# Linear attention with k and v of a token group in one product, and a top-2 expert router fed with raw rows

## The diff under test

In the linear attention the loop over k and v is dropped: one matmul takes both, as a moving operand of twice as many columns. In the expert layer the router now works on the rows before their norm: `x2` is turned two tiles at a time, ScalarE copies the result to the new tile `XR`, and the logits are multiplied by the reciprocal root (`st[:, 3]`) afterwards. The copy of `xf` into its second half moves from VectorE to ScalarE, the normed rows are turned after the logits, ScalarE copies them out after the router's exponent, and the addition of `x2` to the residual moves behind the choice of experts.

```diff
@@ linear attention, TensorE
                             if h1 > h0:
-                                for a in range(2):
-                                    ins = nc.tensor.matmul(o[:, a, h0:h1], XT[:, c0 + late:c0 + late + 128],
-                                                           kv[:, a, h0:h1], start=True, stop=True)
+                                ins = nc.tensor.matmul(o[:, :, h0:h1], XT[:, c0 + late:c0 + late + 128],
+                                                       kv[:, :, h0:h1], start=True, stop=True)
@@ moe_top2
+        XR = sb("XR", [128, T // 2 * P])
...
+        raw_ps, raw_sb, dup_ok = sem("raw_ps"), sem("raw_sb"), sem("dup_ok")
@@ VectorE
-                link(tt(xf[:, :, 0:64], x2[:], bcl(st[:, 3, :], 64), ALU.mult))
-                nc.vector.tensor_copy(xf[:, :, 64:128], xf[:, :, 0:64]).then_inc(x_ok, 1)
-                tt(K.h[:], K.h[:], x2[:], ALU.add)
+                tt(xf[:, :, 0:64], x2[:], bcl(st[:, 3, :], 64), ALU.mult).then_inc(x_ok, 1)
...
                 dve.wait_ge(lg_ps, 1)
-                link(nc.vector.tensor_reduce(by_half(s1[:, 0]), logits, AX.X, ALU.max))
-                tt(lg[:].rearrange("p (u i) e -> p i u e", i=2), logits,
-                   by_half(s1[:, 0]).unsqueeze(3).to_broadcast([P, 2, T // 2, NE]), ALU.subtract).then_inc(lg_ok, 1)
+                link(tt(lg[:].rearrange("p (u i) e -> p i u e", i=2), logits,
+                        by_half(st[:, 3]).unsqueeze(3).to_broadcast([P, 2, T // 2, NE]), ALU.mult))
+                link(nc.vector.tensor_reduce(s1[:, 0], lg[:], AX.X, ALU.max))
+                tt(lg[:], lg[:], bcl(s1[:, 0], NE), ALU.subtract).then_inc(lg_ok, 1)
                 dve.wait_ge(le_ok, 1)
...
                 nc.vector.tensor_copy(st[:, 0, :], st[:, 3, :]).then_inc(lp_ok, 1)
+                link(tt(K.h[:], K.h[:], x2[:], ALU.add))
@@ ScalarE
+                for q in range(3):
+                    act.wait_ge(raw_ps, q + 1)
+                    nc.scalar.copy(XR[:, q * GRP:(q + 1) * GRP], ps[:, q, 0:GRP]).then_inc(raw_sb, 1)
                 root_act(nc, act, st[:], var_ready, std_ready)
+                act.wait_ge(x_ok, 1)
+                nc.scalar.copy(xf[:, :, 64:128], xf[:, :, 0:64]).then_inc(dup_ok, 1)
+                act.wait_ge(lg_ok, 1)
+                nc.scalar.activation(lg[:], lg[:], ACT.Exp).then_inc(le_ok, 1)
                 for g in range(NG):
                     act.wait_ge(tr_ps, g + 1)
                     nc.scalar.copy(XF[:, g * GRP:(g + 1) * GRP], ps[:, g, 0:GRP]).then_inc(xf_sb, 1)
-                act.wait_ge(lg_ok, 1)
-                nc.scalar.activation(lg[:], lg[:], ACT.Exp).then_inc(le_ok, 1)
@@ TensorE
-                pe.wait_ge(x_ok, 1)
-                transposes(nc, K, lambda t: xf[:, t, :], P, 128, tr_ps)
+                pair_transposes(nc, K, x2, raw_ps)
                 for t in range(T):
                     r = slice(64 * (t % 2), 64 * (t % 2) + 64)
-                    pe.wait_ge(xf_sb, t // 3 + 1)
+                    pe.wait_ge(raw_sb, t // 6 + 1)
                     ins = nc.tensor.matmul(ps[0:P, 6 + t % 2, t // 2 * NE:(t // 2 + 1) * NE],
-                                           XF[r, t * P:(t + 1) * P], rT[r], start=True, stop=True)
+                                           XR[r, t // 2 * P:(t // 2 + 1) * P], rT[r], start=True, stop=True)
                 ins.then_inc(lg_ps, 1)
+                pe.wait_ge(dup_ok, 1)
+                transposes(nc, K, lambda t: xf[:, t, :], P, 128, tr_ps)
                 pe.wait_ge(lp_ok, 1)
                 pe.wait_ge(ex_ok, 3)
                 for g in range(NG):
+                    pe.wait_ge(xf_sb, g + 1)
```

## The computation

```python
h = h + _L1_attn_ref(_layernorm(h), Wq, bq, Wk, bk, Wv, bv)   # linear attention, 8 heads
h = h + _L1_ffn_ref(_layernorm(h), ...)                       # attention, then top-2 of 8 experts

# linear attention (q, k, v are turned so that a head holds a group of tokens)
q = softmax(to_heads(x @ Wq.T + bq), axis=-1)
k = softmax(to_heads(x @ Wk.T + bk), axis=-2)
v = to_heads(x @ Wv.T + bv)
context = einsum('bhnd,bhne->bhde', k, v)
out = einsum('bhnd,bhde->hbne', q * sqrt(d), context)

# experts
flat = _rmsnorm(x, ln2_w).reshape(-1, 64)
probs = softmax(flat @ router_w.T)
tp, ti = top_k(probs, 2)
weights = sum(one_hot(ti) * tp / (sum(tp) + 1e-9))
for e in range(8):
    out += weights[:, e] * ((silu(flat @ w1[e].T) * (flat @ w3[e].T)) @ w2[e].T)
return x + out
```

## The kernel as it stood

| what | value |
| --- | --- |
| time, median of 3 runs (lowest to highest) | 1493.29 us (1484.88 to 1511.24) |
| profiled execution: its time, its span | 1493.87 us, 1492.3 us |
| busy: PE, DVE, ACT, POOL | 1139.1, 954.0, 830.3, 419.9 us |
| mean granted clock of TensorE | 0.829 of full speed |
| 291.0 to 317.8 us (k and v): PE busy, granted clock | 26.80 us of 26.80, 0.50 |
| 524.0 to 531.5 us (turning, logits): PE busy, granted clock | 7.17 us of 7.50, 0.50 |
| 531.5 to 543.0 us (choice): PE busy, DVE busy, granted clock | 1.92 us, 7.74 us, 0.50 |
| 543.0 to 640.0 us (expert products): PE busy, granted clock | 89.23 us of 97.00, 0.96 |
| ACT exponent of q, 128x1152 (L1268) | 1.16 us |
| one ACT copy of a turned group, 128x342 (L1977) | 0.445 us |

### Its profile

How to read it: one execution, slowest core, us unless ns; L and a number is a source line. 1 busy time by engine, 2 the same in 40 slices (tenths; PEclk the granted TensorE clock), 3 DMA queues, 4 the chain that set the end, 5 groups by cost and what they waited for, 6 DMA issues and landing times. The chain is left out here.

```text
span 1492.3 us, 29144 instructions
## 1 busy us (share of the span) xinstructions
PE 1139.1 (76%) x11557; PEld 640.2 (43%) x11557; DVE 954.0 (64%) x1905; ACT 830.3 (56%) x1651; POOL 419.9 (28%) x470
## 2 busy tenths in 40 slices
PE   5667955582779769946999999879899999999240
PEld 3456944481434344442333333354345555446220
DVE  0466468637891257765675555354699999997624
ACT  0451323111207633358999999621689999996110
POOL 0006303100001200000000000010579999996424
PEclk9788877556658969956999999859799999999575
DMA  6100000021000000000000000020000000001021
GB/s 139 27 1 2 3 4 9 7 29 45 3 0 1 2 0 1 1 2 3 1 2 1 1 1 2 1 44 1 1 2 2 2 2 2 2 2 54 22 44 26
DMA packets 42996, 18.48 MB, mean 12 GB/s; under 512 B 38176, under 2 KB 41682, under 8 KB 42606
## 3 DMA queue, kind: packets, MB, share of 16 engines
q1 hardware_dynamic: 41134, 15.55, 5.0%
q0 software_dynamic: 1728, 1.08, 0.4%
HBM read 13.11 MB, written 3.48 MB: 11 GB/s over the span
## 5 line engine op out<-in xcount | busy, mean ns | idle before, releaser
L3408 POOL TENSOR_SCALAR da_AD<-da_QH,da_KH 128x256 f32<-128x256 f32 x320 | 288.0, 921 | 79.9 <-ACT da_QH L3373 57.5
L3391 ACT ACTIVATE da_AD<-ps,da_NK 128x256 f32<-128x256 f32 x760 | 288.0, 827 | 0.3
L3342 DVE TENSOR_TENSOR da_AD<-ps,da_KH 128x1024 f32<-128x1024 f32 x240 | 274.2, 1214 | 0.5
L2385 ACT ACTIVATE pt_PT<-ps 128x1024 f32<-128x1024 f32 x288 | 266.2, 1105 | 5.8 <-PE ps L2455 5.5
L3489 PE MATMUL ps<-da_AD,dw_win 128*32 128x256 f32 x4080 | 246.8, 386 | 20.2 <-ACT da_AD L3391 14.0
L3489 PEld LDWEIGHTS ps<-da_AD,dw_win 128*32 128x32 f32 x4080 | 120.9, 110 | 143.3 <-ACT da_AD L3391 40.7
L2421 PE MATMUL ps<-pt_PT,pa_V 128*32 128x512 f32 (+3 forms) x1536 | 155.3, 498 | 8.2 <-DVE pt_Yc L2362 3.2
L2369 DVE TENSOR_TENSOR pt_PT<-pt_PT,pt_keep 128x512 f32<-128x512 f32 x128 | 84.3, 690 | 61.2 <-ACT pt_PT L2385 60.1
L2562 POOL TENSOR_TENSOR sw_W<-sw_W,sw_eye 32x512 f32<-32x512 f32 x1 | 1.1, 1052 | 343.5 <-DMA sw_b<-in_L_ffn_b_dram 343.5
L2455 PE MATMUL ps<-pt_QT,pt_KT 12*128 12x512 bf16 (+3 forms) x768 | 80.3, 334 | 3.3 <-DVE pt_KT L2327 0.5
L2421 PEld LDWEIGHTS ps<-pt_PT,pa_V 128*32 128x32 f32 x1536 | 38.8, 109 | 64.7 <-issue 63.2
(11 more groups left out here) (751 smaller groups left out, 2147.9 us busy)
## 6 DMA issues: line engine op xcount, KB each, us to landing
em_xs<-in_x_dram SPq DMA_DIRECT2D x2, 1152.0 KB, 9.8
em_xs<-in_x_dram SPq DMA_DIRECT2D x2, 1024.0 KB, 14.1
cp_xbuf<-ci_zero SPq DMA_DIRECT2D x1, 672.0 KB
cp_XS<-cp_xbuf SPq DMA_DIRECT2D x8, 84.0 KB, 2.3
cp_ybuf<-cp_YS SPq DMA_DIRECT2D x8, 84.0 KB, 2.0
ew_win<-in_L_ffn_w_dram SPq DMA_DIRECT2D x2, 320.0 KB
em_WS<-in_L_tok_W_dram SPq DMA_DIRECT2D x8, 72.0 KB
la_blk<-la_scratch SPq DMA_DIRECT2D x8, 64.1 KB
```

What stands on the lines that cost most here:

```text
L2385: nc.scalar.activation(PT[:, n % RING, 2 * i:2 * i + 2, :], ps[:, b0:b0 + 2, :], ACT.Exp, scale=SCALE).then_inc(exp_ok, 1)
L3342: nc.vector.tensor_tensor(AD[:, n % RING], bc(QD[:, u % 2], 4), bcl(kk, SELP), ALU.max).then_inc(ad_dve, 1)
L3391: ins = nc.scalar.activation(AD[:, n % RING, q], QA[:, u % 2], ACT.Abs, bias=NK[:, u, s:s + 1])
L3408: ins = nc.gpsimd.tensor_scalar(AD[:, n % RING, q], QH[:, u], KH[:, u, s:s + 1], None, ALU.max)
```

## A guess before measuring

Both stages were taken as chains with TensorE or VectorE alone at work, so cuts show in the total. 12.5 us from linear attention and 6 from the expert layer make 18.5: 1493.3 becomes about 1475 us, range 1462 to 1489.

## Timing with the edit

New time over old: 0.9858, so faster.

With the change the kernel takes 1491.11 us (median of 20 runs, 1464.73 to 1498.77), the kernel before 1503.62 us (median of 20 runs beside it, 1484.88 to 1513.29). The ratio on record is 0.9858 with a 95% interval of 0.981 to 0.9907: of 1503.62 us, 21 us less, between 14 and 29. The runs of each kernel fall into a lower and an upper group (before, nine up to 1496.17 us and eleven from 1502.46; after, six up to 1476.57 and fourteen from 1489.35), and since the ratio takes only the six lowest runs after but thirteen before, four of them of the upper group, it is on the high side: lower against lower the medians differ by 17.2 us, upper against upper by 15.5, and all 20 against all 20 by 12.5.

What follows compares the result with a forecast made beforehand.

Steps and rivals of the forecast that it cites:

- k and v in one product: Linear attention: half the records cost about 13 us instead of 25.83, as weight loads set the pace; 12.5 us off.
- The 206 ns: Linear attention: 16 context products of 129 columns take 3.29 us, 206 ns each, so moving width does not set the pace.
- the router on raw rows: Expert layer: logits made during the norm, so the choice starts at about 526.3 instead of 532.26 us; 6 us off.
- A term that did not come: Expert layer: three ScalarE copies ahead of the root may delay the normed rows by 0.4 us, to 523.5 us.
- A limit that was not met: Linear attention: DMA traffic for `blk` should land near 317 us, when TensorE turns it; a faster clock gives no more.
- The feared loss: Expert products: TensorE, idle longer, gets its full clock later; 20 us lost, run near 1495 us; slower by over 2%: 0.02.
- the level that the gain was taken from: Whole kernel: 1493.3 us taken as the time before the change, from which 18.5 us were subtracted.

## Afterwards

### Why the prediction was right about the gain and missed the time

The prediction was 1475 us, 18.5 us under 1493.3, with a range of 1462 to 1489 us; measured were 1491.11 us against 1503.62, which is 12.5 us less by the medians and 21 us less (14 to 29) by the ratio, 0.9858.

- **Main cause: k and v in one product.** It was taken as 12.5 us, since the pace goes with the loading of 128 columns of weights and half as many loads are left. This held. With the two products for k and v they took 25.7 us, with one 12.98 us, in both traces that have it, at the same granted clock of 0.50 and at 215 to 217 ns a record either way. (The 206 ns that the prediction set beside it, for products of 129 columns, came from a stretch in which the clock was rising; at 0.50 throughout, the same products took 3.51 us for 16, or 219 ns, and the conclusion stands.) Split into products with 64 columns of weights each, twice the instructions took 22.9 us with neighbours in the same half of the array, one load every 106 to 107 ns but where the order changes halves, and 12.9 us (54 ns a record) with neighbours in different halves. So the columns of weights set the time, not the number of instructions. The stage as a whole gained 10.5 us between the two profiles, and from the first of these products on 13.0 us beside two other executions of the same old code, in which the clock did not rise behind the products.
- **Second cause: the router on raw rows.** It was taken as 6 us: the logits are made beneath the norm and leave the path to the choice of experts. The block, from its first operation to the first expert product, went from 25.50 us to 19.17, and to 19.15 with this part of the change alone. The moves of the copy and the addition by themselves only delayed the turning by 0.4 us, as forecast (1.15 us on ScalarE against 0.76 on VectorE); that such a run's block was 1 us shorter came from a higher clock over the logits.
- **A term that did not come:** 0.4 us of delay for the square root behind three copies. The nine turnings ran directly behind the stage before, at the full clock (1.07 us), so the copies ended at 506.5 us and the root waited for VectorE until 508.22, 3.35 us into the block, as it had before. Without this term the forecast of 6 us would have been 6.4; the block gave 6.3.
- **A limit that was not met:** the DMA that brings q back was to land just as TensorE wants it. It ended near 314 us and TensorE came at 316.12 us, after the two groups of products for the context, 3.5 us each at the 0.50 clock. So the sum was not cut by it. At twice the clock these products would have been done, by an estimate from these rows, up to 3.5 us sooner, and TensorE would have met the limit; that was not tried.
- **The feared loss did not come:** the expert products behind the choice were to lose up to 20 us if the clock rose later. From the first of them to the next stage's first table load it was 97.5 us before and 97.4 after.
- **The step that failed was the level that the gain was taken from.** 1493.29 us was the median of three runs; twenty runs of the same kernel have 1503.62, and the range, built around 1475, ended 2 us below the median that was measured; the measured ratio laid on 1493.29 us gives 1472 us, inside it. The traces show what moves the level: the stage with the top-1 experts and the start of the attention behind it, untouched by the change, took 82.6, 93.7 and 111.4 us in three of them, at granted clocks of 0.83, 0.74 and 0.60. A gain of 19 us, 13.0 and 6.3, is smaller than that. It was sized rightly and laid on a number that itself moves by some 1%.

What the parts leave over cannot be settled run by run. 13.0 and 6.3 us make 19.3, inside the 14 to 29 measured. In the pair of profiles the same sum is 16.8 of 22.9 us, and the other 6.1 us lie in code that is alike in both. With one product for k and v alone the ratio was 0.984 (0.978 to 0.990), 15 to 33 us, more than the 13 us that its stage can give; the rest of that is put down to the same scatter, by the spread seen in the unchanged stages, and not shown apart. With the expert layer's change alone the ratio was 0.9938, 9 us less, but the median of all its runs lay 3 us above that of the kernel before. So the totals show that the two changes together gain some 12 to 21 us, and only the times of the two stages show how the gain divides.

The Trainium skill says in "TensorE: Matmul & The Clock Gate", section "LDWEIGHTS (loading the stationary operand)", that the time of a weight load goes with its columns and not with its rows. The runs agree: at the 0.50 clock and 65 rows the loads start 213 ns apart with 128 columns and 107 with 64, and 16 loads of 128 columns at 128 rows, later in the same stage, took 218 ns each (3.49 us), where those of k and v took 217. By that section's formula 128 columns would take 107 ns, as an estimate; here, in 32-bit floats, a load of 128 took 213 and a product two loads, and the measurement decides. The Trainium skill says in "TensorEngine Tiling (Array Packing)", section "Tiling Modes", that different tiles can load and multiply in parallel; the 12.9 against 22.9 us of the halved products agree with it.

### What to carry to other kernels

Where a run of small products shares its stationary operand, look at the time of a record against the columns it loads: if it does not change with the moving width, give one load all the moving columns that want it. Here that held up to 128 moving columns; wider ones were not tried for k and v. A small product that waits for a norm which only scales its rows can take the raw rows and be scaled afterwards; what counts is how much of the chain then lies beneath work that has to be done anyway, here 6.3 us. And before a gain of one per cent is laid on a measured time, see how far the unchanged stages move from one trace to the next.

### What the runs showed of the hardware that was not expected

- TensorE was busy for the whole of 25.6 us on k and v before, and 12.9 us after, and the granted clock stayed at 0.50, the 1.2 GHz level, through both, in every trace here.
- The same 419 records, of the top-1 expert stage and the start of the attention behind it, took 71.0 to 97.7 us of TensorE's time from one execution to another, at mean clocks of 0.83 to 0.60.
- Two weight loads of 64 columns each, for different halves of the output partitions, took 107 ns together; for the same half 213 ns, one after the other. A split side by side gave the old two-product loop the same 12.9 us as the merge; the two together were not tried.
